# Three attention stages in one pair stream: the values product moved behind the second transposes, two empty steps taken out, the first projections two steps earlier

## The chip, the cores and the metric

The kernel runs on one core of a Trainium2 chip as one program. The metric is the time of an execution on the device in microseconds (us); lower is better. Engines are named as in the profile: PE (TensorE matmul), PEld (its weight loads), DVE (VectorE), ACT (ScalarE), POOL (GpSimd), SP (SyncE). They run on their own and meet at semaphores. Each takes its instructions strictly in the order of the program.

## What is computed

The reference is four layers on `x` (4 sequences of 256 tokens, 128 features), each an attention part and a feed-forward part. The change touches the first three parts, which the kernel runs as one stream:

```python
x = x + _L0_xattn_ref(_layernorm(x), ctx, ctx, causal_mask, w_q, w_k, w_v, w_o)   # first cross attention, 16 heads of 64
x = x + _L0_ffn_ref(_layernorm(x), wqkv, ...)                                     # two local layers
x = x + _L1_xattn_ref(ctx, _layernorm(x), ...)                                    # second cross attention, 16 heads, 512 keys
...
def _layer(x, wqkv, qs, ksc, wo, lg, lb, w1, b1, w2, b2):                         # one local layer
    q, k, v = jnp.split(shift_token(x) @ wqkv, 3, axis=-1)                        # 8 heads of 64
    q, k = rotary_xpos(l2norm(q) * qs, l2norm(k) * ksc)
    x = x + local_attention(q, k, v) @ wo                                         # windows of 64
    a, g = jnp.split(layernorm(shift_token(x)) @ w1 + b1, 2, axis=-1)
    return x + (a * gelu(g)) @ w2 + b2
```

## The kernel before

**The pair stream.** `PairAttention` handles attention for a pair of heads of one sequence at a time. The pairs of the three stages stand in one list: 32 of the first cross attention (`FirstCross`), 32 of the local layers (`LocalLayers`: two layers of four sequences make eight fronts, numbered 0 to 7 here and called layers 0 to 7, four pairs each), 64 of the second cross attention (`SecondCross`). Between two stages the list has two empty entries (`pause`), so that the first local pair stands at step 34. Every engine walks over the same steps s, from -3 on.

**One step on PE.** The half pairs are u = 2s and 2s+1. In step s PE does the transposes of half pair 2s-3, `between` part 0, the values product of pair s-3, `between` part 1, the transposes of half pair 2s-2, the scores of pair s+1, `between` part 2. The transposes (line L201) wait for POOL's normalisation of the half pair (L309) and for the copy that empties their PSUM bank (L264: DVE for odd u, ACT for even u). The scores (L189) wait for DVE's masks of the pair before (L289). ACT does the exponentials (L244), the copy of the attention output (L253), L264 for even u. DVE does the masks, L264 for odd u, the reciprocals (L272), on which POOL's normalisation waits.

**What hangs in `between`.** Each stage has its own work there. The first cross attention projects queries and keys of pair s+3 in part 2 (`project_qk`, L395 and L396; ACT copies them, L442, one step later), values of pair s (`project_v`, L407), the output of pair s-4 (`project_out`, L417). On DVE it adds the output of a sequence to `x`, and two steps later normalises it (`RowNorm.rows`: three small operations, L344 to L346, and two TENSOR_SCALAR of 128x128, L348) in part 0.

A local layer i runs its front in the steps before its first pair (step 4i of the local count): turn z at -5; project q and k of tile 0 and 1 at -4 (L593), with times_cos on DVE (L789), times_sin and add_sin on POOL (L751, L758); at -3 DVE sums squares of both tiles (L794), then scales them for the norm (`norms_in`, L798), both in part 0, that is ahead of DVE's L264; ACT takes the logarithm and exponential (L689, L690); at -2 DVE ends the norm (L771 to L804), scales k (L809), PE projects v in part 1 (L602), ACT copies it (L710), PE turns q and k of tile 0 (L614) in part 2, and of tile 1 at -1. The gated MLP of layer i hangs behind its last pair: `hidden` (L653), the multiply on DVE (L847), `project_mlp` (L661).

DVE's table of the local pieces is walked in its order within a part, and the pieces of the first cross attention come before those of the local layers within the same part.

Of the kernel before, what the change touches and what calls it, by code (L numbers as in the profile page):

```python
# [17 lines left out]
ALU = mybir.AluOpType  # L18
# [4 lines left out]
P = 128  # L23
NT = S // P
# [118 lines left out]
class PairAttention:  # L143
# [73 lines left out]
    def pe(self, nc, pe, between, first, steps, before_scores, before_values):  # L217
        for s in range(first, steps):
            if self.has((2 * s - 3) // 2):
                self.pe_turn(nc, pe, 2 * s - 3)  # L220
            between(s, 0)
            if self.has(s - self.LAG):
                before_values(s - self.LAG)
                self.pe_values(nc, pe, s - self.LAG)
            between(s, 1)
            if self.has(s - 1):
                self.pe_turn(nc, pe, 2 * s - 2)
            if self.has(s + 1):
                before_scores(s + 1)
                self.pe_scores(nc, pe, s + 1)  # L230
            between(s, 2)
# [121 lines left out]
class FirstCross:  # L353
# [3 lines left out]
    HP, RING, PV, OUT, QK = H16 // 2, 4, 4, 5, 6  # L357
    N = B * HP
    LAST = HP + 3

    def __init__(self, net, sems):
        self.net, self.m = net, net.cross0
# [25 lines left out]
    def pe(self, nc, pe, attn):  # L388
# [33 lines left out]
        def between(s, part):  # L422
            if part == 0 and 0 <= s - 4 < self.N:
                project_out(s - 4)
            if part == 0 and 0 <= s < self.N:
                project_v(s)
            if part == 2 and 0 <= s + 3 < self.N:
                project_qk(s + 3)

        def before_scores(p):  # L430
            pe.wait_ge(self.qk_copied, p + 1)
# [5 lines left out]
    def act(self, nc, act, link):  # L437
        net, m = self.net, self.m

        def copy_qk(p):  # L440
            act.wait_ge(self.qk_ready, p + 1)
            nc.scalar.copy(m["qk"][:, p % self.RING, :], net.ps[:, self.QK, :]).then_inc(self.qk_copied, 1)  # L442

        def copy_v(p):
            act.wait_ge(self.v_ready, p + 1)
            nc.scalar.copy(m["v"][:, p % self.RING, :, :].rearrange("p t n -> p (t n)"), net.ps[:, self.PV, S:2 * S]).then_inc(self.v_copied, 1)

        def between(s, part):
            if part == 0 and 0 <= s + 2 < self.N:
                copy_qk(s + 2)  # L450
            if part == 2:
                if 0 <= s < self.N:
                    copy_v(s)
                if self.batch(s, 1) is not None:
                    self.ctx_norm.seed(nc, act, link, self.batch(s, 1) + 1)
                if self.batch(s, self.LAST + 1) is not None:
                    self.x_norm.seed(nc, act, link, self.batch(s, self.LAST + 1) + 1)
                if s == self.HP + 2:
                    act.wait_ge(self.shares_in, 1)
                    nc.scalar.activation(net.share[:], net.share[:], ACT.Exp).then_inc(self.shares_out, 1)  # L460
        return between
# [56 lines left out]
class LocalLayers:  # L518
# [246 lines left out]
    def dve(self, nc, dve, link, before):  # L765
# [26 lines left out]
        def sum_squares(i, t):  # L792
            dve.wait_ge(self.squares_ready, NT * i + t + 1)
            nc.vector.reduce_sum(net.ssq[:, t, :], m["squares"][:, t, :].rearrange("p (h d) -> p h d", d=DH), AX.X).then_inc(self.summed, 1)  # L794

        def norms_in(i):
            dve.wait_ge(self.summed, NT * (i + 1))
            nc.vector.tensor_scalar(net.veps[:, self.front_cols], net.ssq[:, 0:NT, :].rearrange("p t h -> p (t h)"), 1e-24, 2.0 ** 30,  # L798
                                    ALU.max, ALU.mult).then_inc(self.front_var, 1)

        def norms_out(i):
            rnorm = self.rnorm(i)
# [56 lines left out]
        def between(s, part):  # L859
            self.run(s, part, ((-5, 2, columns), (7, 0, add_output), (-1, 0, lambda i: copy_k(i, 1)), (7, 2, norm_in), (8, 0, norm_out),  # L860
                               (-4, 0, lambda i: times_cos(i, 0)), (-4, 2, lambda i: times_cos(i, 1)),
                               (-3, 0, lambda i: sum_squares(i, 0)), (-3, 0, lambda i: sum_squares(i, 1)), (-3, 0, norms_in),
                               (9, 2, multiply), (-2, 0, norms_out), (-2, 0, lambda i: norm_k(i, 0)), (10, 0, add_mlp),
                               (-2, 2, lambda i: norm_k(i, 1)), (-2, 2, lambda i: copy_k(i, 0))))
        return between
# [229 lines left out]
def attention_layers(net):  # L1095
# [9 lines left out]
    dve_link, act_link = take(2)  # L1105
    a, b, c = FirstCross(net, take(14)), LocalLayers(net, take(32)), SecondCross(net, take(16))
    pause = [None] * 2
    attn = PairAttention(net, a.pairs + pause + b.pairs + pause + c.pairs, take(10), (0, 2, 4))
    b0 = a.N + len(pause)
    c0 = b0 + b.N + len(pause)  # L1110
    first, steps = -3, c0 + c.N + 6

    def each(pieces_a, pieces_b, pieces_c):

# [963 lines left out]
def start(net):  # L2078
# [4 lines left out]
    with nc.Block() as block:  # L2083
# [43 lines left out]
        def _(dve):  # L2127
            link = linker(dve, dve_link)
            nc.vector.memset(net.z_padded[:, 0:NT, :], 0.0)
            nc.vector.memset(net.ones[:], 1.0)  # L2130
            nc.vector.memset(net.ones_b[:], 1.0)
            nc.vector.memset(net.small["p4"][:], -1.0)
            dve.wait_ge(loaded, 48)
# [20 lines left out]
def program(nc, d, out):  # L2154
    es = ExitStack()
    with es:
# [73 lines left out]
        net.cos_t, net.sin_t = sb("cos_t", [P, 2, NT, 2, DH]), sb("sin_t", [P, 2, NT, 2, DH])  # L2230
        net.ones, net.ones_b, net.iota = sb("ones", [P, P]), sb("ones_b", [P, P], BF16), sb("iota", [P, S])
        net.share, net.ident = sb("share", [P, 2]), sb("ident", [P, P])
        net.next_row, net.next_tile = sb("next_row", [P, P]), sb("next_tile", [P, P])


# [130 lines left out]
```

## Time and profile before

| what | value |
|---|---|
| median of 3 runs | 1111.21 us (1109.95 to 1111.22) |
| profiled execution, its own time | 1109.7 us |
| its span in the trace | 1107.9 us |
| PE busy | 955.0 us (86% of the span), 6604 instructions |
| DVE busy | 683.6 us (62%) |
| ACT busy | 596.4 us (54%) |
| POOL busy | 315.4 us (28%) |
| mean granted TensorE clock | 0.945 |

The span is what the trace covers; the profiled execution's own time is 1.8 us longer. Busy shares are averages over stages with different limits: the pair stream fills the trace from some 20 to 755 us, the feed-forward and routing parts the rest. In a timeline row the first number is the start in us, the second the time from the first start to the last end, x the count, and in brackets the idle time just ahead of it and who ended it.

### The profile page before, as it was taken

How to read it: one execution, taken by the hardware profiler on the slowest of the kernel's cores; microseconds unless marked ns; L12 is line 12 of the kernel's file. 1: busy time of each engine (PE TensorE's matmuls, PEld its weight loads, DVE VectorE, ACT ScalarE, POOL GpSimd, SP SyncE). 2: the span in 40 equal slices, each digit the busy share in tenths (PEclk: the TensorE clock that was granted, in tenths of full speed). 3: DMA queues.
4: the chain of work that ended last, by engine and by line, in shares of the span. 5: the costliest groups of instructions: out<-in, count | busy, mean ns of one | idle time of the engine just before them, and what ended most of it. 6: DMA issues, size and time to landing. Idle time of an engine off the chain costs nothing. (4 is left out here: it accounts for less than half of the span.)

```text
span 1107.9 us, 20192 instructions
## 1 busy us (share of the span) xinstructions
PE 955.0 (86%) x6604; PEld 690.5 (62%) x6604; DVE 683.6 (62%) x2623; ACT 596.4 (54%) x1606; POOL 315.4 (28%) x461
## 2 busy tenths in 40 slices
PE   4999997768878878999999999997999963784798
PEld 2777775435555555677777777774777743483468
DVE  2566556576667776565656655653756566886631
ACT  2877775566666766666665665662333312452322
POOL 0433335455444452122232232234000000000080
PEclk9999998889999999999999999997999986886799
DMA  8200000000000000000000600002000040000000
GB/s 282 107 2 1 2 1 1 20 1 1 2 1 1 1 2 1 1 1 1 1 2 1 246 2 1 1 2 58 1 1 1 1 171 0 1 1 22 1 1 20
DMA packets 15548, 26.71 MB, mean 24 GB/s; under 512 B 2347, under 2 KB 12630, under 8 KB 14678
## 3 DMA queue, kind: packets, MB, share of 16 engines
q1 hardware_dynamic: 14934, 23.85, 6.1%
q0 software_dynamic: 512, 1.58, 0.6%
q8 instruction: 54, 0.88, 0.3%
q14 instruction: 48, 0.39, 0.1%
HBM read 24.90 MB, written 0.52 MB: 23 GB/s over the span
## 5 line engine op out<-in xcount | busy, mean ns | idle before, releaser
L309 POOL TENSOR_SCALAR arena<-arena,recip 128x256 f32<-128x256 f32 (+3 forms) x384 | 199.1, 531 | 441.1 <-DVE recip L272 441.0
L244 ACT ACTIVATE arena<-arena,negmax 128x256 f32<-128x256 f32 (+3 forms) x384 | 208.6, 544 | 94.5 <-DVE negmax L289 94.1
L201 PE MATMUL ps<-ident,arena 128*128 128x128 f32 x960 | 156.6, 284 | 21.4 <-DVE arena L264 20.1
L201 PEld LDWEIGHTS ps<-ident,arena 128*128 128x128 f32 x960 | 109.7, 143 | 80.0 <-issue 68.4
L289 DVE CUSTOM_DVE_ANT_0 arena<-ps,kmask_all 128x512 f32<-128x512 f32 x128 | 87.9, 690 | 100.3 <-PE ps L189 98.6
L189 PE MATMUL ps<-arena 64*128 64x256 f32 (+2 forms) x768 | 99.1, 377 | 6.2 <-DVE negmax L289 5.6
L213 PE MATMUL ps<-arena 128*64 128x128 f32 (+1 forms) x1280 | 100.0, 295 | 0.0
L264 ACT COPY arena<-ps 128x512 f32<-128x512 f32 (+1 forms) x128 | 71.5, 558 | 49.0 <-PE ps L201 46.2
L213 PEld LDWEIGHTS ps<-arena 128*64 128x64 f32 x1280 | 71.0, 138 | 41.1 <-issue 32.3
L289 DVE CUSTOM_DVE_ANT_0 arena<-ps,mask 128x256 f32<-128x256 f32 x128 | 48.9, 421 | 68.8 <-PE ps L189 45.5
L264 DVE COPY arena<-ps 128x512 f32<-128x512 f32 (+1 forms) x128 | 83.4, 651 | 2.8 <-PE ps L201 2.7
L1375 ACT ACTIVATE arena<-ps 128x512 f32<-128x512 f32 x72 | 42.9, 597 | 70.9 <-PE ps L1334 70.9
L189 PEld LDWEIGHTS ps<-arena 64*128 64x128 f32 x768 | 61.1, 187 | 26.2 <-issue 15.5
L1346 PEld LDWEIGHTS ps<-experts,arena 128*128 128x128 f32 x576 | 67.0, 192 | 8.1 <-issue 8.1
L244 ACT ACTIVATION_READ_ACCUMULATOR arena<-arena,negmax 128x1 f32 x384 | 71.9, 187 | 0.0
L1346 PE MATMUL ps<-experts,arena 128*128 128x128 f32 x576 | 67.1, 275 | 0.0
L1334 PE MATMUL ps<-arena,experts 128*128 128x512 f32 x144 | 67.0, 611 | 0.0
L1429 DVE SCALAR_TENSOR_TENSOR arena<-ps,arena 128x512 f32<-128x512 f32 x72 | 48.9, 689 | 21.1 <-ACT arena L1375 19.8
L1992 POOL TENSOR_SCALAR arena<-arena,cols 128x1024 f32<-128x1024 f32 x8 | 25.2, 3167 | 109.1 <-ACT arena L1974 109.1
L1698 POOL TENSOR_TENSOR x_all<-x_all,rows 128x1024 f32<-128x1024 f32 x1 | 2.4, 2352 | 173.9 <-DVE arena L101 173.9
L1247 PE MATMUL ps<-ident,arena 128*128 128x128 f32 x48 | 10.6, 378 | 46.8 <-DVE arena L101 46.8
L751 POOL TENSOR_TENSOR experts<-arena,sin_t 128x512 f32<-128x512 f32 x32 | 40.3, 1280 | 31.8 <-ACT arena L698 31.8
(316 smaller groups left out, 1795.6 us busy)
## 6 DMA issues: line engine op xcount, KB each, us to landing
experts<-in_fc SPq DMA_DIRECT2D x1, 2304.0 KB, 10.1
experts<-in_proj SPq DMA_DIRECT2D x1, 2304.0 KB, 14.0
experts<-in_inter SPq DMA_DIRECT2D x1, 2048.0 KB, 9.8
experts<-in_output SPq DMA_DIRECT2D x1, 2048.0 KB, 14.7
arena<-in_L_ffn_wqkv SPq DMA_DIRECT2D x2, 768.0 KB
rows<-in_rows SPq DMA_DIRECT2D x1, 1090.0 KB, 6.0
arena<-in_L_xattn_Wkv SPq DMA_DIRECT2D x1, 1024.0 KB, 8.2
arena<-in_L_ffn_w SPq DMA_DIRECT2D x2, 341.0 KB
```

What stands on the lines that cost most here:

```text
L189: done = nc.tensor.matmul(self.net.ps[:, self.score_bank + j, kind.cols[i] + a:kind.cols[i] + b], kind.qT(where, j, qt), kind.kT(where, j, ...
L201: last = nc.tensor.transpose(net.ps[:, self.turn_bank + u % 2, dst:dst + P], net.probs[:, u % 4, src:src + P], net.ident[:])
L213: last = nc.tensor.matmul(net.ps[DH * j:DH * (j + 1), self.out_bank, q:q + n], kind.v(where, j, k), net.probsT[:, (2 * s + j) % 4, at:at + ...
L244: nc.scalar.activation(x, x, ACT.Exp, bias=net.negmax[:, u % 4, i:i + 1], scale=-1.0, accum_out=net.sums[:, u % 4, i:i + 1]).then_inc(self ...
L264: copy(net.probsT[:, u % 4, 0:width], net.ps[:, self.turn_bank + u % 2, 0:width]).then_inc(copied, 1)
L289: nc.vector.tensor_tensor_reduce(out=net.probs[:, u % 4, c], in0=net.ps[:, self.score_bank + u % 2, c], in1=kind.mask(where)[:, c], scale= ...
L309: nc.gpsimd.tensor_scalar(x, x, net.recip[:, u % 4, i:i + 1], 1.0, ALU.mult, ALU.mult).then_inc(self.normed, 1)
L751: last = nc.gpsimd.tensor_tensor(y[:, :, :, a:a + 32], x[:, :, :, b:b + 32], sin[:, :, a:a + 32].unsqueeze(2).to_broadcast([P, 2, H8, 32]) ...
L1334: nc.tensor.matmul(net.ps[:, c, :], net.fc[:, e, c * P:(c + 1) * P], zT[:, j * BANK:(j + 1) * BANK], start=True, stop=True).then_inc(fc_re ...
L1346: last = nc.tensor.matmul(net.ps[:, 4 + v % 2, t * P:(t + 1) * P], hid[:, v % 2, c, t * P:(t + 1) * P], net.proj[:, e, c, :], start=c == 0 ...
L1375: nc.scalar.activation(relu[:, i % 4, :], net.ps[:, i % 4, :], ACT.Relu).then_inc(relu_ready, 1)
L1429: nc.vector.scalar_tensor_tensor(hid[:, g % 2, c, :], net.ps[:, c, :], 0.0, relu[:, c, :], ALU.max, ALU.mult).then_inc(hid_ready, 1)
```

## The change

Three parts. PE's step is put in another order: both transposes before the values product, the values product directly in front of the scores. The two empty entries between the first cross attention and the local layers go, and the first cross attention projects queries and keys five steps ahead (`LEAD`) where it did three, copying them four steps ahead where it did two; the walk begins at step -5. In the local layers the second sum of squares and `norms_in` move from part 0 to part 2 of their step, behind DVE's L264, and `norms_in` becomes a SCALAR_TENSOR_TENSOR with a tile of constants in place of a TENSOR_SCALAR with two constants.

```diff
@@ PairAttention.pe
             between(s, 0)
+            if self.has(s - 1):
+                self.pe_turn(nc, pe, 2 * s - 2)
+            between(s, 1)
             if self.has(s - self.LAG):
                 before_values(s - self.LAG)
                 self.pe_values(nc, pe, s - self.LAG)
-            between(s, 1)
-            if self.has(s - 1):
-                self.pe_turn(nc, pe, 2 * s - 2)
             if self.has(s + 1):
@@ FirstCross
+    LEAD = 5
-            if part == 2 and 0 <= s + 3 < self.N:
-                project_qk(s + 3)
+            if part == 2 and 0 <= s + self.LEAD < self.N:
+                project_qk(s + self.LEAD)
-            if part == 0 and 0 <= s + 2 < self.N:
-                copy_qk(s + 2)
+            if part == 0 and 0 <= s + self.LEAD - 1 < self.N:
+                copy_qk(s + self.LEAD - 1)
@@ LocalLayers.dve
-            nc.vector.tensor_scalar(net.veps[:, self.front_cols], net.ssq[:, 0:NT, :].rearrange("p t h -> p (t h)"), 1e-24, 2.0 ** 30,
-                                    ALU.max, ALU.mult).then_inc(self.front_var, 1)
+            nc.vector.scalar_tensor_tensor(net.veps[:, self.front_cols], net.ssq[:, 0:NT, :].rearrange("p t h -> p (t h)"), 1e-24,
+                                           net.unit[:], ALU.max, ALU.mult).then_inc(self.front_var, 1)
-                               (-3, 0, lambda i: sum_squares(i, 0)), (-3, 0, lambda i: sum_squares(i, 1)), (-3, 0, norms_in),
+                               (-3, 0, lambda i: sum_squares(i, 0)), (-3, 2, lambda i: sum_squares(i, 1)), (-3, 2, norms_in),
@@ attention_layers
-    attn = PairAttention(net, a.pairs + pause + b.pairs + pause + c.pairs, take(10), (0, 2, 4))
-    b0 = a.N + len(pause)
+    attn = PairAttention(net, a.pairs + b.pairs + pause + c.pairs, take(10), (0, 2, 4))
+    b0 = a.N
-    first, steps = -3, c0 + c.N + 6
+    first, steps = -a.LEAD, c0 + c.N + 6
@@ start, program
+            nc.vector.memset(net.unit[:], 2.0 ** 30)
+        net.unit = sb("unit", [P, 16 * NT])
```

## Rows read from the trace of the kernel before

**Rows 1.** Busy time of the engines in two steady stretches (PE, PEld, DVE, ACT, POOL).
```profile
45.00:165.00 120.00, 120.00 (x855) 88.38 (x856) 70.11 (x341) 91.08 (x295) 44.38 (x95) 1.00 0.01 1
450.00:740.00 290.00, 286.94 (x2464) 212.80 (x2464) 175.35 (x578) 176.53 (x459) 83.23 (x122) 1.00 0.07 25
```
**Rows 2.** Timeline of PE, first cross attention: transposes that begin steps 16, 17, 29, 30, 31.
```profile
102.63 0.60 PE L201 MATMUL ps<-ident,arena 128*128 128x128 f32 x4
107.69 0.60 PE L201 MATMUL ps<-ident,arena 128*128 128x128 f32 x4
168.37 0.60 PE L201 MATMUL ps<-ident,arena 128*128 128x128 f32 x4
172.73 0.60 PE L201 MATMUL ps<-ident,arena 128*128 128x128 f32 x4
180.36 0.60 PE L201 MATMUL ps<-ident,arena 128*128 128x128 f32 x4
```
**Rows 3.** Timeline of PE at the start: second projection and first scores.
```profile
22.39 1.22 PE L395 MATMUL ps<-arena 128*128 128x256 f32 x2 [0.68 <-ACT experts L442]
24.40 2.08 PE L189 MATMUL ps<-experts 64*128 64x256 f32 x8
```
**Rows 4.** Timeline of PE, handover and layers 0 to 2.
```profile
189.38 1.09 PE L201 MATMUL ps<-ident,arena 128*128 128x128 f32 x4 [5.93 <-DVE arena L264]
201.66 0.82 PE L189 MATMUL ps<-arena 64*128 64x128 f32 x8
216.18 3.62 PE L602 MATMUL ps<-arena 128*128 128x512 f32 x4
223.33 1.07 PE L614 MATMUL ps<-ident,arena 128*128 128x128 f32 x8 [1.52 <-ACT arena L710]
244.95 0.87 PE L201 MATMUL ps<-ident,arena 128*128 128x128 f32 x3 [4.08 <-DVE arena L264]
251.82 1.06 PE L614 MATMUL ps<-ident,arena 128*128 128x128 f32 x8 [0.89 <-ACT arena L710]
```
**Rows 5.** Timelines of POOL and DVE, front of layer 0.
```profile
182.90 2.49 POOL L751 TENSOR_TENSOR experts<-arena,sin_t 128x512 f32<-128x512 f32 x2
186.27 2.33 POOL L758 TENSOR_TENSOR arena<-arena,experts 128x1024 f32<-128x1024 f32 x1
...
184.18 2.34 DVE L794 TENSOR_REDUCE ssq<-experts 128x16 f32<-128x1024 f32 x2
```
**Rows 6.** Timelines of POOL and DVE, just behind it.
```profile
189.41 1.84 POOL L309 TENSOR_SCALAR arena<-arena,recip 128x256 f32<-128x256 f32 x4 [0.81 <-DVE recip L272]
...
189.96 0.42 DVE L773 SCALAR_TENSOR_TENSOR rnorm<-nwt,seed 128x32 f32<-128x32 f32 x1
```
**Rows 7.** Two source lines of DVE (ns min/median/max, first and last start); timeline of POOL.
```profile
L348 DVE TENSOR_SCALAR z_padded<-x_all,mv,rstd x8: 339/344/347, 89.5 to 227.2; 128x128 f32<-128x128 f32 x8
...
L2054 DVE SCALAR_TENSOR_TENSOR x_all<-arena,r_e,x_all x8: 341/346/1124, 1059.9 to 1062.5; 128x128 f32<-128x128 f32 x8
...
1055.86 5.13 POOL L1992 TENSOR_SCALAR arena<-arena,cols 128x1024 f32<-128x1024 f32 x1 [109.15 <-ACT arena L1974]
```
**Rows 8.** Timelines of DVE, POOL, PE and ACT in layer 4, steady state.
```profile
304.40 1.83 DVE L798 TENSOR_SCALAR veps<-ssq 128x32 f32<-128x32 f32 x1
...
303.83 2.36 POOL L758 TENSOR_TENSOR arena<-arena,experts 128x1024 f32<-128x1024 f32 x1
...
307.98 1.60 PE L661 MATMUL ps<-arena 128*128 128x128 f32 x12 [0.63 <-DVE arena L847]
314.26 1.06 PE L614 MATMUL ps<-ident,arena 128*128 128x128 f32 x8 [0.89 <-ACT arena L710]
...
312.66 0.48 ACT L264 COPY arena<-ps 128x384 f32<-128x384 f32 x1 [1.86 <-PE ps L201]
```
**Rows 9.** Timelines of POOL and PE in the second cross attention.
```profile
562.97 1.36 POOL L309 TENSOR_SCALAR arena<-arena,recip 128x512 f32<-128x512 f32 x2 [5.06 <-DVE recip L272]
...
565.19 1.09 PE L213 MATMUL ps<-arena 128*64 128x128 f32 x16
```

## The prediction

> **What bounds the kernel now.** I read the table of stretches first. In the first cross attention PE is busy 120.00 of 120.00 us, in the second 286.94 of 290.00 [rows 1]: whatever only moves work there is worth nothing. A step of the first cross attention takes 5.06 us; without the projections of queries and keys, as in step 29, it takes 4.36; step 30, which carries the two query-key projections of local layer 0 instead, takes 7.63 [rows 2]. The slack lies between these stretches, so next came PE's timeline from the handover on. PE waits 5.93 us in step 32 for DVE's L264, then four transposes take 1.09 where they took 0.60: the clock has fallen to its low level of 1.2 GHz after the idle time [rows 2, 4]. The first local scores start at 201.66, 21.3 us after step 31 began. The mark that I use for each layer is L614, where PE first turns q and k: 223.33 for layer 1, 251.82 for layer 2, 314.26 for layer 4 [rows 4, 8]. DVE's timeline shows what PE waits for. Ahead of L264, DVE does two sums of squares, 1.17 us each, and then `norms_in`, which takes 1.83 us for 32 columns. It starts at 304.40 and ends at 306.23; POOL's L758 ends at 306.19 [rows 8]. So DVE is held until POOL's instruction is over.
>
> **Start: costs 3.0 us.** Two more rounds of projection and copy go ahead of the first scores. A round at the start takes 2.01 us at the low clock and a wait of 0.68 for ACT's copy [rows 3]. By the time of the fourth I take the clock to be up, since the projection behind the first scores already ran faster. The first scores then start about 3.95 us later, but at full clock they take 1 us less than the 2.01 us shown: their end is 3.0 later, and every step behind it too. Lower bound 1.4 (two waits of 0.68, the rest is work that steps 27 and 28 no longer have), upper 5.4 (both rounds whole). The new memset lies in DVE's wait for the inputs: nothing; without that cover about 0.2.
>
> **Handover: steps 27 and 28 become what 29 and 30 were.** Step 27 began at 168.37 - 2 x 5.06 = 158.25. Now it begins at 161.25, and step 28 ends at 161.25 + 4.36 + 7.63 = 173.24, which is 7.1 us ahead of 180.36 [rows 2]. From here on two pairs more than before are still under way. No DMA is moved. I write times on the old scale, so that step 29 begins at 180.36.
>
> In step 29 the normalisation of sequence 2 (`RowNorm.rows`) now falls together with step -3 of layer 0. On DVE it stands ahead of the sums of squares: three small operations and two L348. Free, they take about 1.2 us (two of 0.34 [rows 7], three smaller). But POOL is in L751 until 185.39 and in L758 from 186.27 to 188.60 [rows 5]. Here the price is open. From above: L773, an operation of DVE with two inputs in SBUF, takes 0.42 for 32 columns and ends at 190.38, with the second of four POOL instructions of 0.46 [rows 6]; so I let one operation through at each end of a POOL instruction. L798, a TENSOR_SCALAR as L348 is, was held by L758 itself [rows 8]. Then the masks end at 184.2 (as DVE's L794 shows), the five operations end at 188.9, behind L758. From below: eight L2054, also with two inputs in SBUF, ran in POOL's L1992, most at 0.35, though one took 1.12 [rows 7]; then they end near 185.8. I take the upper bound, because L773 and L798 are the nearer rows: one the same kind of operation, the other the same POOL instruction.
>
> By the Trainium skill (SBUF — State Buffer, Who interferes with whom) a DVE instruction with two SBUF inputs contends with a GpSimd instruction that reads SBUF, and the loser blocks fully. L773 agrees, L2054 at 0.35 does not. By the page the sum is the one taken here, by L2054 alone it is the first rival's.
>
> Held, the chain goes on: sum of squares to 190.1, L264 to 190.7, so PE begins step 30 at 190.75, after 5.4 us idle, again at the low clock. Then, with prices as before the change (low for the first six us): two transposes, output, two v projections, values and scores take until 199.4. Here the new order costs something: ACT's copy of the output now waits for values that stand behind the v projection, so its three copies come after it and PE's L614 starts at 200.5. Step 31 takes 4.8 more: first local scores at 205.3, 24.95 us after 180.36 instead of 21.3. Gain: 7.1 - 3.65 = 3.5, start included.
>
> **Layers 1 and 2.** The pairs left over now run here. Layer 1, from first scores to L614: before 21.67 us [rows 4]. Now, instruction by instruction, 22.15 at full clock; PE stands still three times, 1.4, 1.4 and 2.3 us, for DVE's masks and POOL's normalisation, which waits behind L751 and L758. In the new order the second transposes and all behind them wait as well, where the v projection could run before. Before, the clock fell at this place: L602 took 3.62 us [rows 4]. If it falls again, about 5 us of work takes 2.5 more. I take half: loss 1.75 (0.5 to 3.0). In layer 2 the normalisation of sequence 3 falls on step -3, with POOL as busy. Held, L264 ends at about 245.7 instead of 244.9, the old wait of 4.08 comes back: loss 0.5 (-0.2 to 0.9).
>
> **Layers 3 to 7.** L264, for which PE waits, moves ahead of the second sum and `norms_in`. The new operation has two inputs in SBUF; held until 306.19 as L773 was held, it lets the multiply begin at 306.25 instead of 306.68, and `project_mlp` at 307.55 instead of 307.98: 0.43. The copies that now come after the values take back 0.28: from `project_mlp` to L614 it was 6.28 (314.26 - 307.98), of it 1.60 from ACT's L264 [rows 8]; now values and the copy of the output end 4.96 behind `project_mlp`, plus 1.60 gives 6.56. Net 0.15 for each of five layers: 0.75. Not held (0.18 us) it would be 1.05 more in each of four. The waits move: PE then waits for DVE's multiply instead of L264. The logarithm on ACT stays behind its table loads and hides the rest.
>
> **First and second cross attention, the order alone: 0.** Second transposes in front of the values need POOL's normalisation 1 us earlier. In the second cross attention it starts at 562.97 and its first half is done by 563.7; PE would want it at 565.19 [rows 9]. ACT's two copies come 0.3 us later and are due about 2 us after that.
>
> **Sum.** 3.5 - 1.75 - 0.5 + 0.75 = 2.0 us. The profiled execution's own time 1109.7 (span 1107.9 and 1.8 around it) gives 1107.7; the median of the runs is 1.5 above that execution, so 1109.2.
>
> **Rivals.** *DVE is not held by POOL's additions* (as L2054): the norm of sequence 2 costs DVE 1.6 us, PE begins step 30 at 187.75 and goes on at 189.5 with POOL. First local scores come 7.9 earlier, layer 1 loses 3.0, layer 2 gains 0.6, layers 3 to 7 gain 5 x 0.15 + 4 x 1.05 = 5.0. Sum 10.5: 1100.7. For it L2054, against it L773 and L798. Chance 0.28. *Held, but the clock stays up in layers 0 and 1*, because the left-over pairs fill PE: 2.0 + 2.3 (step 30) + 1.25 = 5.5, 1105.7. For it that the low clock followed long waits only; against it that one such wait is in my chain. Chance 0.17. *Slower: in the new order PE waits at the second transposes in the second cross attention.* It decides as soon as the 1.5 us of slack [rows 9] are used up; 0.1 us in each of 64 steps costs 6.4: 1113.6. Against it: POOL waits for DVE there, and is done early each time. Chance 0.06. *Slower: the clock comes up late at the start*, upper bound 5.4: 1111.6; chance 0.05. *The change does nothing for the handover*, since the same wait of 5 us for L264 stands there a step earlier and layers 1 and 2 give back what is left (3.5 - 3.0 - 0.9 + 0.75 = 0.3): 1110.9. Chance 0.14. My forecast: 0.30.
>
> **Chances and range.** 0.2% is 2.2 us, about what a measurement of this kernel can tell from no change. Each case's chance is split by where its spread of some 2.5 us lies to that bound (faster, same, slower): forecast 0.13, 0.15, 0.02, its own range 1106.5 to 1111.5; not held 0.27, 0.01, 0; clock up 0.15, 0.02, 0; nothing 0, 0.12, 0.02; late clock 0, 0.04, 0.01; waits in the second cross attention 0, 0, 0.06. Sums: faster 0.55, same 0.34, slower 0.11. The range reaches to the not-held case and to late start and layer 1 in full: 1099 to 1112.5.
>
> **What would show it.** Right: DVE's five operations of the norm in step 29 stretched to some 4.7 us, `norms_in` still 1 us or more and ending with L758, PE waiting near 5 us in step 30, first local scores near 198. `norms_in` at 0.2 in all eight layers and first scores near 194 would show the first rival. First scores of the whole stream more than 5 us later than 24.40 would show the late clock. Waits at L201 in the second cross attention would show the slower rival. Wrong altogether if PE waits for POOL in many steps, which no row here shows.

## The result, and the profile after

The changed kernel takes 1093.77 us (median of four runs, 1093.67 to 1095.42) against 1110.66 us beside it: a ratio of 0.9856, interval 0.9841 to 0.987, 16.9 us faster. The forecast was 1109.2 with a range from 1099.0. The time lies below the range. Lines of the kernel after count one more from L360 on (L614 is now L615, while L264 and L348 keep their numbers); the kernels of the experiments have their own shifts, named where it matters.

Busy time of the engines after, in the two steady stretches of [rows 1] (cut shorter, since the stages end earlier):

```profile
45.00:160.00 115.00, 115.00 (x843) 86.33 (x844) 68.01 (x330) 90.79 (x294) 45.01 (x96) 1.00 0.01 1
450.00:700.00 250.00, 246.27 (x2187) 187.61 (x2186) 157.94 (x524) 154.23 (x412) 74.09 (x109) 1.00 0.08 29
```

PE is as full as before. It does more of the work in the same time: a step of the first cross attention, 5.06 us in [rows 2], now takes 4.91 (the timeline has the transposes that begin two steps at 100.88 and 105.79). What changed is seen in one step of the second cross attention. Timeline of PE before, then after, from the first transposes of a step to those of the next:

```profile
568.35 0.66 PE L201 MATMUL ps<-ident,arena 128*128 128x128 f32 x4
568.84 0.39 PE L994 MATMUL ps<-arena 128*128 128x128 f32 x2
569.06 1.02 PE L962 MATMUL ps<-kv_in,arena 128*128 128x512 f32 x2
570.01 1.09 PE L213 MATMUL ps<-arena 128*64 128x128 f32 x16
571.04 0.66 PE L201 MATMUL ps<-ident,arena 128*128 128x128 f32 x4
571.63 1.14 PE L189 MATMUL ps<-arena 64*128 64x256 f32 x8
572.69 0.66 PE L201 MATMUL ps<-ident,arena 128*128 128x128 f32 x4
```

```profile
550.61 0.66 PE L201 MATMUL ps<-ident,arena 128*128 128x128 f32 x4
551.10 0.39 PE L995 MATMUL ps<-arena 128*128 128x128 f32 x2
551.32 1.02 PE L963 MATMUL ps<-kv_in,arena 128*128 128x512 f32 x2
552.18 0.60 PE L201 MATMUL ps<-ident,arena 128*128 128x128 f32 x4
552.71 1.09 PE L213 MATMUL ps<-arena 128*64 128x128 f32 x16
553.74 1.14 PE L189 MATMUL ps<-arena 64*128 64x256 f32 x8
554.80 0.66 PE L201 MATMUL ps<-ident,arena 128*128 128x128 f32 x4
```

The same instructions, no bracket of idle time in either: 4.34 us and 4.19. Here 128\*128, 128\*64 and 64\*128 are the rows and columns of the array that a product's weights fill; I call this the form of the weights. Transposes and projections are full (128\*128), values fill half the columns (128\*64), scores half the rows (64\*128). From start to start the key projection takes 0.95 when the values follow and 0.86 when full transposes follow; the second transposes take 0.59 when the scores follow and 0.53 when the values follow. The values in front of the scores cost nothing extra (1.03 and 1.03).

The start and the handover after, timeline of PE (to be read beside [rows 3, 4]):

```profile
22.01 1.22 PE L396 MATMUL ps<-arena 128*128 128x256 f32 x2 [0.68 <-ACT experts L443]
27.51 1.22 PE L396 MATMUL ps<-arena 128*128 128x256 f32 x2 [0.68 <-ACT experts L443]
29.51 2.08 PE L189 MATMUL ps<-experts 64*128 64x256 f32 x8
...
181.81 1.09 PE L201 MATMUL ps<-ident,arena 128*128 128x128 f32 x4 [5.16 <-DVE arena L264]
195.60 0.82 PE L189 MATMUL ps<-arena 64*128 64x128 f32 x8
213.29 3.54 PE L603 MATMUL ps<-arena 128*128 128x512 f32 x4
219.77 1.06 PE L615 MATMUL ps<-ident,arena 128*128 128x128 f32 x8 [1.17 <-ACT arena L711]
242.12 1.76 PE L201 MATMUL ps<-ident,arena 128*128 128x128 f32 x6 [5.25 <-DVE arena L264]
250.06 1.06 PE L615 MATMUL ps<-ident,arena 128*128 128x128 f32 x8 [1.18 <-ACT arena L711]
311.09 1.06 PE L615 MATMUL ps<-ident,arena 128*128 128x128 f32 x8 [1.18 <-ACT arena L711]
```

The first scores come 5.11 us later, the fourth projection still at the low clock (1.22 us, 0.70 at the full one). From the second projection on (22.01 here, 22.39 in [rows 3]) it is 5.49 us more, both rounds whole. PE still waits 5.16 us for L264. DVE and POOL ahead of that, their timelines after (beside [rows 5, 7]), and below the same engines in layer 4 (beside [rows 8]):

```profile
175.47 1.17 DVE L345 TENSOR_TENSOR nwt<-nwt,veps 128x2 f32<-128x2 f32 x1
177.13 2.80 DVE L348 TENSOR_SCALAR z_padded<-x_all,mv,rstd 128x128 f32<-128x128 f32 x2
180.99 0.68 DVE L264 COPY arena<-ps 128x512 f32<-128x512 f32 x1
...
177.50 2.36 POOL L759 TENSOR_TENSOR arena<-arena,experts 128x1024 f32<-128x1024 f32 x1
```

```profile
302.12 1.36 DVE L799 SCALAR_TENSOR_TENSOR veps<-ssq,unit 128x32 f32<-128x32 f32 x1
303.40 1.25 DVE L848 SCALAR_TENSOR_TENSOR arena<-ps,cols,arena 128x256 f32<-128x256 f32 x3
...
301.03 2.36 POOL L759 TENSOR_TENSOR arena<-arena,experts 128x1024 f32<-128x1024 f32 x1
```

POOL's L759 ends at 179.86 and 303.39. DVE's L348 and L799 end with it, as the forecast had it.

**Where the time went.** Start times of PE's marks in the timelines of the kernel before, the one after and those of the experiments, as lengths in us: from the span's start to the first scores, then from mark to mark. The marks are the first turned q and k of a layer (L614 before), the first key projection of the second cross attention (L962 before) and the last values (L213). The columns are the kernel before, the one after, and `e1` (order), `e4` (norm ops), `e6` (both), `e5` (steps and lead), `e9` and `e10` of the next section.

| stretch | before | after | order | norm ops | both | steps and lead | e9 | e10 |
|---|---|---|---|---|---|---|---|---|
| to first scores | 24.40 | 29.51 | 24.35 | 23.97 | 23.68 | 29.37 | 24.32 | 24.05 |
| to layer 0 | 173.30 | 161.27 | 168.79 | 169.34 | 169.45 | 166.51 | 166.96 | 165.31 |
| to layer 1 | 25.63 | 28.99 | 26.30 | 25.74 | 27.91 | 29.29 | 25.76 | 25.73 |
| to layer 2 | 28.49 | 30.29 | 29.58 | 26.94 | 29.70 | 32.15 | 27.69 | 27.00 |
| to layer 7 | 157.12 | 152.55 | 156.54 | 155.07 | 152.52 | 158.36 | 155.61 | 152.47 |
| to key projection | 22.13 | 22.10 | 22.62 | 21.13 | 22.09 | 22.16 | 20.78 | 20.78 |
| to last values | 321.29 | 312.58 | 312.58 | 321.33 | 312.59 | 321.31 | 311.94 | 311.89 |

Of the 15.1 us that the kernel after has gained at the last values, 8.7 are in the second cross attention, where I had put nothing. How fine such readings are can be seen from the probe `p1` of the next section, which runs the kernel before unchanged ahead of its own products: its trace reads 24.53, 174.32, 25.64, 29.22, 157.86, 20.76 and 321.29. So the last stretch repeats to 0.01 us, while the others differ by up to 1.4 us between two traces of the same instructions.

### The profile page after: what moved, and what is told of

The parts are those of the page before. It is cut to its first block and busy times, and to the rows that moved or that the text cites. A ratio compares the mean times of both kernels' runs of the same rounds, so it can differ in the third digit from the quotient of the medians.

```text
span 1091.9 us, 20193 instructions
## 1 busy us (share of the span) xinstructions
PE 942.1 (86%) x6604; PEld 690.3 (63%) x6604; DVE 683.5 (63%) x2624; ACT 590.4 (54%) x1606; POOL 316.7 (29%) x461
## 5 line engine op out<-in xcount | busy, mean ns | idle before, releaser
L201 PE MATMUL ps<-ident,arena 128*128 128x128 f32 x960 | 152.8, 281 | 15.5 <-DVE arena L264 12.1
L201 PEld LDWEIGHTS ps<-ident,arena 128*128 128x128 f32 x960 | 113.5, 143 | 67.3 <-issue 55.4
L213 PE MATMUL ps<-arena 128*64 128x128 f32 (+1 forms) x1280 | 98.6, 292 | 0.0
L213 PEld LDWEIGHTS ps<-arena 128*64 128x64 f32 x1280 | 70.5, 137 | 31.7 <-issue 25.9
L264 DVE COPY arena<-ps 128x512 f32<-128x512 f32 (+1 forms) x128 | 83.4, 652 | 3.1 <-PE ps L201 3.0
L253 ACT COPY arena<-ps 128x128 f32<-128x128 f32 (+1 forms) x96 | 28.8, 300 | 86.8 <-PE ps L213 86.5
L264 ACT COPY arena<-ps 128x512 f32<-128x512 f32 (+1 forms) x128 | 72.2, 564 | 1.1 <-PE ps L201 1.1
L1248 PE MATMUL ps<-ident,arena 128*128 128x128 f32 x48 | 11.1, 390 | 46.1 <-DVE arena L101 46.1
```

The source lines that it names most:

```text
L201: last = nc.tensor.transpose(net.ps[:, self.turn_bank + u % 2, dst:dst + P], net.probs[:, u % 4, src:src + P], net.ident[:])
L213: last = nc.tensor.matmul(net.ps[DH * j:DH * (j + 1), self.out_bank, q:q + n], kind.v(where, j, k), net.probsT[:, (2 * s + j) % 4, at:at + ...
L253: nc.scalar.copy(dst, net.ps[:, self.out_bank, 0:dst.shape[-1]]).then_inc(self.out_copied, 1)
L264: copy(net.probsT[:, u % 4, 0:width], net.ps[:, self.turn_bank + u % 2, 0:width]).then_inc(copied, 1)
```

## The experiments

The theory after the result: the order itself saves PE's time in every step of the two cross attentions (theory A); and it does so because PE changes the form of its weights three times a step instead of four (theory C). Rivals: the gain comes from the empty steps and the lead, or from the norm operations, or from buffers that come free earlier.

**Each part alone, or left out.** `e1_order_only`, on the kernel before:

```diff
+            if self.has(s - 1):
+                self.pe_turn(nc, pe, 2 * s - 2)
+            between(s, 1)
             if self.has(s - self.LAG):
                 before_values(s - self.LAG)
                 self.pe_values(nc, pe, s - self.LAG)
-            between(s, 1)
-            if self.has(s - 1):
-                self.pe_turn(nc, pe, 2 * s - 2)
```

> The kernel before with the order alone changed: second transposes in front of the values, values directly in front of the scores; pauses, projections three steps ahead and the norm operations as before. Theory A (the order itself saves PE 0.15 us in each of some 29 steps of the first cross attention and 0.17 us in each of some 64 of the second, though PE never waited there): 4.4 + 10.9 = 15 us less, up to 1 us given back in the local layers, 1095 to 1098 us; a step of the first cross attention takes 4.90 us instead of 5.06, two of the second 8.86 instead of 9.21. Rival, my prediction's step (the order alone is worth 0; the gain comes with the pause and the norm operations): 1110 to 1112 us, 5.06 us for a step.

Measured: 1100.51 us, ratio 0.9919 (0.9906 to 0.9932), 9.6 us faster. The two cross attentions give 4.5 and 8.7 us (table, order), where A had 4.4 and 10.9; the local layers take back 1.7, not much more than the scatter of such readings. The total is 2.5 us short of what A expected; the forecast's 0 is out.

`e2_old_order` is the kernel after with that diff the other way round.

> The kernel after with the old order of PE's step; no pause, projections five steps ahead and moved norm operations kept. Theory A: all but a few of the 16.9 us are lost again, 1107 to 1111 us. Rival (the order is worth 0 in the cross attentions and costs something in the local layers): 1091 to 1094 us.

Measured: 1105.05 us, ratio 0.9951 (0.9937 to 0.9966). Without the order two thirds of the gain are gone, and 5 us stay, 2 more than A expected.

`e4_norm_ops_only`, on the kernel before, has the new `norms_in` with its tile of constants and

```diff
-                               (-3, 0, lambda i: sum_squares(i, 0)), (-3, 0, lambda i: sum_squares(i, 1)), (-3, 0, norms_in),
+                               (-3, 0, lambda i: sum_squares(i, 0)), (-3, 2, lambda i: sum_squares(i, 1)), (-3, 2, norms_in),
```

> The kernel before with the third part alone: the second sum of squares and the scaling of the sums (as an operation with two SBUF inputs) two parts later in the step. My prediction: 0.15 us in each of five layers, 1110.0 us. Rival: the 0.5 us that each of layers 3 to 6 lost in the trace after comes from this part, 0.5 in each of five to seven layers: 1107 to 1108.5 us.

Measured: 1100.37 us, ratio 0.9918 (0.9903 to 0.9932), more than either side expected. The largest piece is at the handover, 4.0 us. There DVE's L264 now stands behind one sum of squares only, and PE's wait of 5.93 us in [rows 4] is 2.91, for POOL now. Timelines of PE and DVE in this kernel:

```profile
185.50 1.12 PE L201 MATMUL ps<-ident,arena 128*128 128x128 f32 x4 [2.91 <-POOL arena L309]
...
183.31 1.22 DVE L794 TENSOR_REDUCE ssq<-experts 128x16 f32<-128x1024 f32 x1
184.45 0.68 DVE L264 COPY arena<-ps 128x512 f32<-128x512 f32 x1
```

`e8_norm_ops_moved_old_operation` has only that pair of lines, with the old TENSOR_SCALAR in `norms_in`.

> The kernel before with the second sum of squares and the scaling moved by two parts, the scaling still the old operation with one SBUF input and two constants. If the place in DVE's order is what gains (PE waits for the copy that stood behind both): 1100 to 1101.5 us. If the kind of operation is what gains: 1108 to 1110 us.

Measured: 1100.73 us, ratio 0.9919 (0.9903 to 0.9934). The place gains; the kind of operation gains nothing that these runs can tell.

`e5_pause_and_lead_only`, on the kernel before: the empty entries out, and

```diff
-            if part == 2 and 0 <= s + 3 < self.N:
-                project_qk(s + 3)
+            if part == 2 and 0 <= s + self.LEAD < self.N:
+                project_qk(s + self.LEAD)
```

with LEAD 5, its copies and the walk's begin to match.

> The kernel before without the empty steps and with the projections five steps ahead, nothing else. Theory (the parts add up; the kernel with the old order less the one with the norm operations alone is 1105.05 - 1100.37 = 4.7): this part costs 3 to 5 us, 1113 to 1115 us, of it about 5 to 6 at the first scores. Rival, my prediction (start cost 3.0 inside a handover gain of 3.5, then 1.75 and 0.5 lost in layers 1 and 2): 1.25 us less, 1109 us.

Measured: 1115.32 us, ratio 1.0048 (1.0032 to 1.0065): slower alone. It loses 5.0 at the start, gains 6.8 up to layer 0, and loses 3.7 in each of the next two stretches.

`e6_order_and_norm_ops` is the first two parts together, empty steps and lead of three kept.

> The kernel before with the new order and the moved norm operations; empty steps and projections three steps ahead kept. Theory (order and norm operations add up, 9.6 and 9.8 us): 1090.5 to 1092 us, 2 to 3 us faster than the kernel after. Rival (without the empty steps the new order gains something more): 1094 to 1097 us.

Measured: 1094.9 us, ratio 0.9871 (0.9851 to 0.9891), in the rival's range. The parts do not add up: 9.6 and 9.8 give 14.5. The kernel after is 0.0015 below this, with intervals that overlap, so that the empty steps and the lead, given the rest, change hardly anything.

**The order in some steps only.** `e3_order_in_cross_only` is the kernel after, with the transposes placed by step; `e7_order_in_cross_and_norm_ops` does the same to `e6`:

```diff
+    attn.values_last = lambda s: s < b0 or s >= c0
```

> The kernel after, with the new order only in the steps of the two cross attentions and the old one in the steps of the local layers. If the order saves the same kind of thing in each step of the local layers (0.1 to 0.17 us in some 64 steps) this loses 4 to 8 us against the kernel after: 1098 to 1102 us. If, as my prediction has it, the order costs the local layers (the copies behind the values come later: about 1 us at the handover and 0.28 in each of five layers), it gains 1 to 2.5 us: 1091.5 to 1093 us.

> As the run with order and norm operations, but in the steps of the local layers the old order: theory (the old order in the local layers was worth 2.0 us beside the kernel after) 1088 to 1090 us. Rival (that gain was bound to the handover without empty steps): no faster than the run with the new order everywhere.

Measured: 1091.72 us, ratio 0.9834 (0.9821 to 0.9847), and 1092.01 us, ratio 0.9843 (0.9825 to 0.9861). Both are some 2 to 3 us below their kernels with the new order everywhere, with intervals that overlap a little. So the local layers taken together lose a little by the order, as the forecast had it, and the theory of an equal saving in each of their steps is out. The second run is 2 us above what I expected of it.

**The change of form by itself.** `p1_probe` appends products that nobody reads behind the last stage; as blocks of one kind or cycles of several (F full, C half columns, R half rows). The orders of before and after are

```diff
+            run([('F', 2), ('C', 16), ('F', 2), ('R', 8)], 12,
...
+            run([('F', 4), ('C', 16), ('R', 8)], 12,
```

> The kernel before with a probe appended behind its last stage, which adds matrix products that nobody reads: full ones (128 rows, 128 columns of weights, as the transposes), half columns (128 by 64, as the values) and half rows (64 by 128, as the scores), the same 48, 192 and 96 of them in several orders, with no wait in between. Theory C (TensorE pays about 0.16 us less per step because it changes the form of its weights three times a step instead of four): the order of before, 12 cycles of full, half columns, full, half rows, takes about 1.9 us longer than the 12 cycles of full, half columns, half rows; forms changed sixteen times a cycle take some 20 us longer than four times; full products with two sets of weights in turn take as long as in blocks. Rival (the gain came from buffers that came free earlier, not from TensorE itself): all orders take the same within 0.3 us.

Timeline of PE in the probe: first rows of the patterns (each product leaves two records; some rows show only the beginning of their group). L2215, L2206 and L2224 are C, R and F in blocks, L2189 begins the order of before, L2194 that of after, L2199 F and C in turn, L2209 F and R, L2220 C and R, L2229 the order with sixteen changes a cycle, L2234 F with two sets of products in turn (other weights, other data, another PSUM bank), L2239 the same in blocks:

```profile
1163.66 0.71 PE L2189 MATMUL ps<-ident,arena 128*128 128x128 f32 x4
1224.96 1.16 PE L2194 MATMUL ps<-ident,arena 128*128 128x128 f32 x8
1283.92 1.16 PE L2199 MATMUL ps<-ident,arena 128*128 128x128 f32 x8
1319.76 20.99 PE L2206 MATMUL ps<-arena 64*128 64x256 f32 x192
1340.68 1.16 PE L2209 MATMUL ps<-ident,arena 128*128 128x128 f32 x8
1376.87 21.18 PE L2215 MATMUL ps<-arena 128*64 128x128 f32 x384
1397.88 1.92 PE L2220 MATMUL ps<-arena 128*64 128x128 f32 x32
1443.73 10.98 PE L2224 MATMUL ps<-ident,arena 128*128 128x128 f32 x96
1454.55 0.39 PE L2229 MATMUL ps<-ident,arena 128*128 128x128 f32 x2
1553.17 1.16 PE L2234 MATMUL ps<-ident,arena 128*128 128x128 f32 x8
1574.71 1.50 PE L2239 MATMUL ps<-ident,arena 128*128 128x128 f32 x12
```

From start to start: the order of before 61.30 us, of after 58.96. That is 2.34 for 12 changes less, 0.195 each. In blocks the same products take 21.0, 20.9 and 10.8, together 52.8, so 48 changes cost 8.5 and 36 cost 6.2: 0.17 to 0.18 each. Pairs of forms in turn, over their blocks and by 24 changes, give 0.17 (F and C, 35.84), 0.19 (F and R, 36.19) and 0.16 (C and R, 45.85). With sixteen changes a cycle (from 1454.55) it takes 98.6, 37 us over the order of before where I expected 20. But that pattern has 96 full products, not the 48 that the expectation gives it: one F, four C, one F, two R, 48 times. The 48 too many are 10.8 us; the 26.5 left over 144 more changes are 0.18 each, as elsewhere in the probe. Two sets of full products in turn cost nothing: 21.54 us, and 21.6 in blocks. Every product has weights of its own in both, so this control says that the change of operands and of PSUM bank between groups, which comes with each change of form, is not what costs. Theory C holds, with 2.34 for 1.9 us. The rival is out.

`m1_transposes_last` and `m2_values_in_halves` change the order in the kernel before, in the cross attentions. The core of m1 is below; m2 has `pe_values` in two halves with `pe_turn` between them, then the scores.

```diff
+                if self.has(s - self.LAG):
+                    before_values(s - self.LAG)
+                    self.pe_values(nc, pe, s - self.LAG)
+                if self.has(s + 1):
+                    before_scores(s + 1)
+                    self.pe_scores(nc, pe, s + 1)
+                if self.has(s - 1):
+                    self.pe_turn(nc, pe, 2 * s - 2)
```

> The kernel before; in the steps of both cross attentions, the last four before the local layers left out, values come directly in front of the scores as in the new order, but the second transposes come behind the scores instead of in front of the values. All else as before. Theory C (three changes of form a step, wherever the transposes stand): the second cross attention takes 312 to 314 us from its first key projection to its last values, as with the new order (312.6; 321.3 before). Rival (what pays is that the second transposes come early and their copies are done sooner): 320 us or more.

> The kernel before; in the steps of both cross attentions (the last four before the local layers left out) the values are cut into two halves with the second transposes between them: six changes of form a step instead of four, with the same products. Theory C: two changes more, about 0.15 us each in 64 steps, 15 to 22 us longer in the second cross attention, 336 to 343 us from its first key projection to its last values. Rival (the order of the forms is worth nothing): 321 us.

Measured for m2 (it, m1 and the probe ran once; the granted clock over the stretch read is 1.00 in all three): 334.57 us from the first key projection to the last values, 13.3 more, 0.21 a step. The direction is C's, the size below its 15 to 22, which had counted two changes more in every step. Every other step has only one: in the steps with the key projection of 512 columns nothing full stands between the second half of the values and the scores. With one and a half on average a change costs 0.14. For m1: 329.54, where C said 312 to 314 and its rival 320 or more. Its timeline of PE (L973 projects the keys, L1040 is ACT's copy of the queries):

```profile
562.74 1.09 PE L201 MATMUL ps<-ident,arena 128*128 128x128 f32 x8
567.40 1.09 PE L201 MATMUL ps<-ident,arena 128*128 128x128 f32 x8
569.01 1.13 PE L973 MATMUL ps<-kv_in,arena 128*128 128x512 f32 x2 [0.29 <-ACT arena L1040]
572.15 1.09 PE L201 MATMUL ps<-ident,arena 128*128 128x128 f32 x8
```

The first of these two steps, without a wait, takes 4.66 us, a step of the same kind before 4.86 (563.49 to 568.35) and after 4.67 (554.80 to 559.47). So the change of form is saved. But the key projection now waits for ACT's copy of the queries, 9.0 us in 28 waits, and another wait for ACT takes 4.5; after, these two are 1.3 and 1.4. Such a step loses more than its bracket shows: it takes 4.75 us (567.40 to 572.15), after 4.20, and 28 times 0.55 is 15.4 of the 17 us that m1 lies above the kernel after. So C's "wherever the transposes stand" is wrong: the saving is there, but in that place something comes late.

**The start.** `r1_projections_catch_up`, on the kernel after:

```diff
-    LEAD = 5
+    EXTRA = (12, 20)          # steps with one projection more; the lead is 3, 4, 5
```

> The kernel after, but the stream begins with three projections of queries and keys as before, and steps 12 and 20 project one pair more, so that from step 20 on the projections are five steps ahead. If the later start (first scores at 29.51 us against 24.40) is lost for good, as the sum of my prediction has it, this gains 4 to 5.8 us against the kernel after: 1088 to 1090 us. Rival (the two extra projections cost as much where they now stand, as work and as a wait for ACT's copy): 1092.5 to 1094 us.

Measured: 1094.45 us, ratio 0.9852 (0.9831 to 0.9874): the rival's, or half a microsecond above it. The first scores come at 24.29, and to layer 0 it takes 166.95 instead of 161.27. Timeline of PE, one extra projection (L399) and the next one:

```profile
83.77 0.70 PE L399 MATMUL ps<-arena 128*128 128x256 f32 x2 [0.90 <-ACT experts L448]
87.37 0.70 PE L399 MATMUL ps<-arena 128*128 128x256 f32 x2 [0.39 <-ACT experts L448]
```

An extra projection takes 1.06 us here, where at the start it took 2.0 at the low clock; but PE now waits for ACT's copies five times, 2.9 us in all. Work and waits together come to about what the start had cost.

**Where the parts get in each other's way.** `e9_old_order_from_handover` and `e10_old_order_handover_to_layer2` are `e7` with

```diff
+    attn.values_last = lambda s: s < b0 - 2 or s >= c0                              # e9
+    attn.values_last = lambda s: s < b0 - 2 or b0 + 8 <= s < b0 + 26 or s >= c0     # e10
```

> As the run with the order in the cross attentions and the norm operations (empty steps kept), but the old order already from the last two steps ahead of the local layers on: new order in the first 32 steps and in the second cross attention alone. If the missing 4 us of order plus norm operations are lost where the new order meets the handover (second transposes of step 33 wait 2.12 us for POOL's normalisation in front of the projection, which then runs 3.62 us at the low clock): the first turned queries of layer 0 come at 188.5 to 189.5 us instead of 192.6 and the time is 1087.5 to 1089 us. Rival (they are lost in the clock or in DVE's queue whatever the order of these steps): 1091 to 1092.5 us.

> As the run before it in this list, with the new order again from layer 2's second step to layer 6's (steps 8 to 25 of the local layers). If what the segments showed holds piece by piece (the new order with the norm operations takes 152.5 us from layer 2's to layer 7's turned queries, the old one 155.0): 2 to 2.5 us less than the run before it, 1085 to 1087 us. Rival (the 2.5 us are one fall of the clock in layer 2 that comes with any order): the same as the run before it.

Measured: 1089.1 us, ratio 0.98 (0.9784 to 0.9817), and 1085.29 us, ratio 0.9782 (0.9769 to 0.9796). In e6 both groups of transposes of step 32 wait for POOL and the projection behind them meets the low clock. Timeline of PE in e6:

```profile
181.71 1.11 PE L201 MATMUL ps<-ident,arena 128*128 128x128 f32 x4 [3.20 <-POOL arena L309]
184.95 1.12 PE L201 MATMUL ps<-ident,arena 128*128 128x128 f32 x4 [1.27 <-POOL arena L309]
185.86 3.62 PE L602 MATMUL ps<-arena 128*128 128x512 f32 x4
```

Added up, the parts alone would bring e6 to layer 0 in 164.8 us, it takes 169.45. With the old order there (e9) it is 166.96, and 2.1 and 2.0 us come back in the next two stretches. So about half of the loss in the first stretch and all of it in the other two lie in the order of these steps; by e10, which runs the same instructions up to there and reads 165.31, it is nearly all of it in the first too. e9's turned queries of layer 0 came at 191.28, not at 188.5 to 189.5; whether anything keeps the other half stays open, since the readings of e9 and e10 differ by 1.65 us. From layer 2 to 7 the new order is worth 3.1 us (155.61 and 152.47), a little over the expectation. e10 is 8 us below the kernel after.

## Why the prediction was wrong, step by step

**First and second cross attention, the order alone: 0.** This step failed, and with it the range. It measured 4.5 and 8.7 us. The fault was made with the first view, in the step from a busy engine to a bound one: from "PE is busy 120.00 of 120.00" [rows 1] I took that moving work there is worth nothing. Busy time held a cost that depends on the neighbour: 0.16 to 0.20 us for a change of form in the probe, one change less in a step, 0.15 us in a step of the first cross attention (5.06 to 4.91) and 0.15 and 0.19 in the two kinds of step of the second. The trace of before had it: the transposes in front of the scores took 0.53 to 0.59 us from start to start, those in front of full products 0.43 to 0.49. By the Trainium skill (TensorEngine Tiling (Array Packing), Tiling Modes) a change of tiling mode, other than a change of tile, drains TensorE; the probe agrees if its forms are the page's modes, with 0.16 to 0.20 us for a change of form. Half-column products alternate between the two halves of the columns, a change of tile; a pair of them takes 0.22 us in a block (21.0 for 96 pairs), no more than one full product (10.8 for 48). The slower rival for this place, waits at the second transposes, did not come: PE waits there for no transposes more than before. Its price was also added up wrongly: 1109.2 and 6.4 make 1115.6, not 1113.6.

**Start: 3.0.** Mis-sized: 5.11, or 5.49 from the second projection on, at the upper bound of 5.4. The clock was not up by the fourth round, so that the late clock, a rival of the prediction with the sign "more than 5 us later than 24.40", came true. The catch-up run shows that this is no pure loss: moved elsewhere the two projections cost as much.

**Handover, DVE held by POOL.** Right. L345 took 1.17, the two L348 2.80, to the end of L759, PE waited 5.16 (5.4 forecast), the first local scores came at 195.60. I had said near 198: about 4.5 us that the order gives until then are missing from that, and the start took 2.1 more. The six us of low clock behind the wait came from no row; PE's projection of v (L603, 185.25 in the timeline after) took 2.21 us, between 1.88 at the full clock and 3.54 at the low one, so the clock was up some 4 us after PE went on. L799 was held in six of the eight layers (1.32 to 1.39 us), not in layers 0 and 2, where POOL was done and it took 0.2. The row that spoke against a hold was read too simply: the eight L2054 of [rows 7] ran under two instructions of POOL, which took 5.13 and 3.17 us where the next ones took 2.84. So POOL was slowed there, by these or by DVE's operations just ahead of them, and the row does not show that the two engines do not meet. The Trainium skill's rule (SBUF — State Buffer, Who interferes with whom), by which the loser of such a meeting blocks fully, agrees with L345, which ended at 176.64 with POOL's L752 (176.63), and with L799 in layer 4; seven of the eight L2054, at 0.35 us, do not bear it out.

**Layers 1 and 2: 1.75 and 0.5.** From the first local scores to layer 1's L615 it is 24.17 against 21.67 in [rows 4]: 2.5, inside the bounds, with L603 at 3.54 as at the low clock before. Layer 2 is 1.8 longer (30.29 and 28.49), outside: the old wait came back with 5.25 us, not 4.08, and with the low clock behind it.

**Layers 3 to 7: 0.15 each.** Too small, and the path was another. From layer 2's to layer 7's turned q and k it is 4.6 us less (157.12 and 152.55), not 0.75; 2.0 of it come with the moved norm operations (155.07 in e4; 155.0 to 155.6 in e2, e3, e7 and e9, which have them and the old order there), 2.5 more with the order (152.5 after, in e6 and in e10). In one layer of the steady state, from layer 4's turned q and k to layer 5's, it takes 30.51 us, before 31.03. L799 was held to L759's end and L848 began at once, as forecast. But PE does not then wait for DVE's multiply, as I had it. It comes late itself, since its product `hidden` runs partly at the low clock. Timeline of PE in layer 4, before, then after:

```profile
301.17 2.86 PE L653 MATMUL ps<-arena 128*128 128x256 f32 x12 [1.52 <-ACT arena L716]
...
298.37 4.54 PE L654 MATMUL ps<-arena 128*128 128x256 f32 x12 [1.99 <-ACT arena L717]
304.78 1.53 PE L662 MATMUL ps<-arena 128*128 128x128 f32 x12
```

The granted clock from layer 3's turned q and k to layer 4's is 0.94 after and 1.00 before; PE's idle time just ahead of `hidden` has grown from 1.52 to 1.99 us. The 0.28 for the later copies was not lost: from the projection of the MLP to L615 it is 6.31 (304.78 to 311.09), before 6.28.

**The norm operations at the handover.** I had priced them only inside the chain with the norm of sequence 2, which took their place there. Alone they are worth 9.8 us, 4.0 of it at the handover, and with the order about 5. That is the second size that was missed.

**The sum without the order: 2.0.** The kernel after with the old order is 5.4 us faster than before (0.9951). So the terms that I did price were 3 us short, and the one at 0 made the rest. No rival had it.

## What to carry to other kernels

A PE that is busy all the time can still be given time back: count how often a step goes from full weights to half columns or half rows, and put the groups with part of the array next to each other, if nothing they wait for comes late. Price a change of order by start-to-start times of the same group with different neighbours, not by idle time. Test each part of a joined change alone: here one part was slower alone and worth nothing beside the others, and the best order differed from stage to stage.

## What the runs showed of the hardware

A change of the form of the weights costs PE 0.16 to 0.20 us in the probe at full clock and leaves no idle time in the timeline. It costs the same in groups as short as one full product and two half rows: 0.18 us (98.6 less 63.6 for its products in blocks, by 192). Two sets of products of the same form cost nothing in turn (21.5 us, and 21.6 in blocks, for 96 products).
